# Attention scores from two float32r parts on two 64-row halves of the array, instead of three bf16 parts on 96 rows

**Profile.** The page is one execution under the profiler, slowest core; times in us unless marked ns, Lnnn a source line. Parts: engine busy times, 40 slices in busy tenths (PEclk is TensorE's granted clock), DMA queues, the critical chain, the costliest instruction groups (busy, mean ns, idle before and its releaser), DMA issues.

```text
span 979.9 us, 22631 instructions
## 1 busy us (share of the span) xinstructions
PE 910.7 (93%) x6626; PEld 458.1 (47%) x6626; DVE 685.0 (70%) x1253; ACT 619.1 (63%) x1236; POOL 244.5 (25%) x460
## 2 busy tenths in 40 slices
PE   2986778999998999999989999999999999999988
PEld 2743566734443444344434444444444443344456
DVE  2387204688877887678767876787778887888545
ACT  2254310278777877677767776777787766777651
POOL 7313200122322232223222322233221222212210
PEclk8997979999999999999999999999999999999999
DMA  8385897166435654375336543664466533562102
GB/s 279 108 249 158 203 200 187 45 88 98 63 73 83 104 70 73 67 102 69 73 65 103 85 64 59 103 89 60 73 89 99 99 49 65 84 98 54 45 18 80
DMA packets 61368, 94.90 MB, mean 97 GB/s; under 512 B 20436, under 2 KB 46312, under 8 KB 58984
## 3 DMA queue, kind: packets, MB, share of 16 engines
q1 hardware_dynamic: 54632, 75.09, 44.3%
q0 software_dynamic: 4032, 14.68, 5.5%
q10 hardware_dynamic: 2624, 4.19, 1.3%
HBM read 72.36 MB, written 20.71 MB: 95 GB/s over the span
## 4 chain that ended last, share of the span: by engine, by line
PE 84%; DVE 4%; issue 4%; ACT 4%; DMA 3%; SPq 1%; POOL 0%; ACTq 0%; DVEq 0%; POOLq 0%
PE ps L1042 23%; PE ps L1027 21%; PE ps L1011 21%; PE ps L951 6%; PE ps L1014 4%; PE ps L1101 3%; PE ps L1059 2%; DMA work<-in_L_ffn_w 2%; PE ps L1070 2%; PE ps L936 1%; DVE qst L783 1%; PE ps L1048 1%; ACT work L691 1%; DVE hn L756 1%; ACT qst L639 1%
## 5 line engine op out<-in xcount | busy, mean ns | idle before, releaser
L835 DVE TENSOR_REDUCE mx<-ps 128x1 f32<-128x512 f32 (+3 forms) x912 | 553.2, 656 | 166.7 <-PE ps L1011 85.0
L691 ACT ACTIVATE work<-ps 128x512 f32<-128x512 f32 (+1 forms) x960 | 485.8, 556 | 201.8 <-PE ps L1027 195.1
L1011 PE MATMUL ps<-kst,qst 96*128 96x512 bf16 (+3 forms) x1152 | 323.2, 331 | 3.6 <-issue 3.6
L1027 PE MATMUL ps<-qst,kst 99*128 99x512 bf16 (+3 forms) x1152 | 312.8, 330 | 10.5 <-ACT work L691 10.0
L1042 PE MATMUL ps<-work,vst 128*32 128x512 f32 (+3 forms) x2304 | 246.2, 499 | 0.8 <-ACT cT L672 0.4
L585 POOL TENSOR_SCALAR_AFFINE_SELECT work<-work 128x512 f32<-128x512 f32 x192 | 121.8, 634 | 469.9 <-ACT work L691 469.9
L1011 PEld LDWEIGHTS ps<-kst,qst 96*128 96x128 bf16 x1152 | 112.5, 98 | 131.5 <-DVE mx L835 67.5
L1027 PEld LDWEIGHTS ps<-qst,kst 99*128 99x128 bf16 x1152 | 102.2, 98 | 147.2 <-ACT work L691 97.7
L1014 PE MATMUL ps<-mask_r,mask_l 128*128 128x128 bf16 x768 | 150.0, 222 | 0.0
L1014 PEld LDWEIGHTS ps<-mask_r,mask_l 128*128 128x128 bf16 x768 | 76.2, 99 | 23.3 <-issue 0.8
L1042 PEld LDWEIGHTS ps<-work,vst 128*32 128x32 f32 x2304 | 45.6, 108 | 84.7 <-issue 49.7
(11 more groups left out here) (93 smaller groups left out, 524.2 us busy)
## 6 DMA issues: line engine op xcount, KB each, us to landing
qst<-q_parts SPq DMA_DIRECT2D x144, 128.0 KB, 6.5
kst<-k_parts SPq DMA_DIRECT2D x144, 128.0 KB, 7.0
work<-in_L_ffn_w POOLq DMA_DIRECT2D x12, 1024.0 KB, 12.1
vst<-v_ones SPq DMA_DIRECT2D x24, 512.0 KB, 10.5
q_parts<-qT SPq DMA_DIRECT2D x48, 128.0 KB, 3.4
work<-in_L_ffn_w ACTq DMA_DIRECT2D x4, 1024.0 KB, 10.2
v_ones<-vt SPq DMA_DIRECT2D x16, 256.0 KB, 3.7
q_parts<-qst SPq DMA_DIRECT2D x16, 192.0 KB, 2.8
```

Of the source, the lines that this page charges most:

```text
L691: act.activation(dst, src, ACT.Exp).then_inc(exp_done, 1)
L835: dve.tensor_reduce(mx[:, heads[0]:heads[-1] + 1, i, half], src, AX.X, ALU.max).then_inc(nat_used, 1)
L1011: last = pe.matmul(o, qst[0:KS, s.u, q0:q0 + P], kst[0:KS, s.u, S * a + k0:S * a + k0 + w], start=True, stop=not diag)
L1027: last = pe.matmul(ps[:, ST_BANK + s.bank(NC, ch), x_h * w:(x_h + 1) * w], kst[0:KM, s.u, S * a + P * j:S * a + P * (j + 1)], qst[0:KM, s. ...
```

**Timings so far.**

| | before |
|---|---|
| median of 3 runs | 984.35 us (981.96 to 986.95) |
| profiled execution, span | 979.9 us |
| TensorE busy | 910.7 us (93%) |
| VectorE busy | 685.0 us (70%) |
| ScalarE busy | 619.1 us (63%) |
| chain that ended last, share of TensorE | 84% |
| one attention step | 32.4 us (17 steps from 300 to 850 us, by the 34 context copies of L672) |

**Reference program.**

```python
h = take(tok_W, x)                                   # (2, 1024, 256)
qkv = layernorm(h) @ Wqkv_w.T + Wqkv_b               # q, k, v: (2, 1024, 16, 16)
mask = triu(full((S, S), -10000.0), 1)
context = q
for _ in range(3):
    scores = einsum('bthd,bshd->bhts', context, k * 0.25) + mask
    context = einsum('bhts,bshd->bthd', softmax(scores), v)
h = h + context.reshape(B, S, 256) @ out_w.T + out_b
z = layernorm(h)
h = h + sum over 8 experts e of (z @ w1[e]) @ w2[e]
```

**Change tried.** Queries, keys and the maximum are split in two float32r parts, and three products of parts stand in 48 rows (50 with the maximum). Heads 0 and 1 of a group stand on rows 0 to 63, heads 2 and 3 on rows 64 to 127, and the tiles of one head go in the order 0, 2, 1, 3. The causal mask, one bf16 product over 128 rows, becomes two over 64 rows. The splits lose their middle part: one ScalarE copy and one GpSimd subtraction per split step, and one each of ScalarE and VectorE per projection tile. Query transposes are 8 in float32 instead of 16 in bf16. Bytes of a stack in DRAM and on chip stay as they were. The 128-wide tiles of rows 0 and 4 share tiles in another grouping; there are still 38 nat tiles.

```diff
-KS = 96
-KM = 99
+HP = 64
+KS = 48
+KM = 50
...
 for _i in range(TB):
+    if _i == 0:
+        NAT += [[(_a, _r, 512 * (_r // 4), P, True) for _a in (_p, _p + 1) for _r in (0, 4)] for _p in (0, 2)]
+        continue
     for _c in range(1 if _i < 4 else 2):
         _w = P * (_i + 1) if _i < 4 else (512 if _c == 0 else P * (_i - 3))
-        _nh = 4 if _w == 128 else 2 if _w == 256 else 1
-        for _h in range(0, HG, _nh):
-            NAT.append((_i, _c, list(range(_h, _h + _nh)), 512 * _c, _w, _i < 4 or _c == 1))
+        _diag = _i < 4 or _c == 1
+        if _w == 128:
+            continue
+        for _heads in ([0, 1], [2, 3]) if _w == 256 else ([0], [2], [1], [3]):
+            NAT.append([(_a, _i, 512 * _c, _w, _diag) for _a in _heads])
...
     if w > 256:
-        return [[0], [1], [2], [3]], 512
+        return [[0], [2], [1], [3]], 512
     return [[0, 1], [2, 3]], w
...
-    B B A mid V A B A B A
-    B A low parts0 B A B qt0 B
+    B B A V A B A B A
+    B A parts0 B A B qt0 B
...
-PIECES_Q = (0, 1, 2, 0, 1, 0)
-PIECES_K = (0, 0, 0, 1, 1, 2)
+PIECES_Q = (0, 1, 0)
+PIECES_K = (0, 0, 1)
...
-        qst = sb("qst", [P, 3, HG * S], BF16)
-        kst = sb("kst", [P, 3, HG * S], BF16)
+        qst = sb("qst", [P, 3, 2 * S], F32R)
+        kst = sb("kst", [P, 3, 2 * S], F32R)
...
             def row_scores(s, c):
...
-                for x_h, a in enumerate(heads):
-                    q0 = 2048 * (i // 4) + 512 * a + P * (i % 4)
-                    o = ps[:, NAT_BANK + s.bank(NN, c), x_h * w:(x_h + 1) * w]
-                    last = pe.matmul(o, qst[0:KS, s.u, q0:q0 + P],
-                                     kst[0:KS, s.u, S * a + k0:S * a + k0 + w], start=True, stop=not diag)
+                for x, (a, i, k0, w, diag) in enumerate(NAT[c]):
+                    at, of = HP * (a // 2), a % 2
+                    q0 = S * (i // 4) + 512 * of + P * (i % 4)
+                    o = ps[:, NAT_BANK + s.bank(NN, c), x * w:(x + 1) * w]
+                    last = pe.matmul(o, qst[at:at + KS, s.u, q0:q0 + P],
+                                     kst[at:at + KS, s.u, S * of + k0:S * of + k0 + w], start=True, stop=not diag)
                     if diag:
-                        last = pe.matmul(o[:, w - P:w], mask_l[:], mask_r[:], start=False, stop=True)
+                        for half in range(2):
+                            last = pe.matmul(o[:, w - P:w], mask_l[at:at + HP, half, :], mask_r[at:at + HP, half, :],
+                                             start=False, stop=(half == 1))
                 last.then_inc(nat_ready, 1)
...
-                for x_h, a in enumerate(chunks[ci]):
-                    t0 = 2048 * T + 512 * a + off
+                for x_h, a in enumerate(chunks[ci]):
+                    at, of = HP * (a // 2), a % 2
+                    t0 = S * T + 512 * of + off
                     last = pe.matmul(ps[:, ST_BANK + s.bank(NC, ch), x_h * w:(x_h + 1) * w],
-                                     kst[0:KM, s.u, S * a + P * j:S * a + P * (j + 1)],
-                                     qst[0:KM, s.u, t0:t0 + w], start=True, stop=True)
+                                     kst[at:at + KM, s.u, S * of + P * j:S * of + P * (j + 1)],
+                                     qst[at:at + KM, s.u, t0:t0 + w], start=True, stop=True)
...
-                for j in range(TB):
-                    last = pe.transpose(misc_bf[0:rows, P * j:P * (j + 1)],
-                                        qn[:, j].rearrange("p a r -> p (a r)")[:, cols], identb[:])
+                for j in range(4):
+                    last = pe.transpose(misc[:, P * j:P * (j + 1)],
+                                        qn[:, 4 * half + j].rearrange("p a r -> p (a r)"), identf[:])
```

More of the change, by code:

```diff
@@ L32 @@
 BF16 = mybir.dt.bfloat16
+F32R = mybir.dt.float32r
 I32 = mybir.dt.int32
@@ L135 @@
 PLAN = plan_step()
-NAT_HALF = sum(c[0] < 4 for c in NAT)
+NAT_HALF = sum(c[0][1] < 4 for c in NAT)
 def plan_experts():
@@ L228, in sem @@
             return ctx.enter_context(nc.semaphore(name))
-        q_d = nc.dram_tensor("q_parts", [BG, 3, 2, GW, 512], BF16, kind="Internal").ap()
-        k_d = nc.dram_tensor("k_parts", [BG, 3, GW, S], BF16, kind="Internal").ap()
+        q_d = nc.dram_tensor("q_parts", [BG, 2, 2, GW, 512], F32, kind="Internal").ap()
+        k_d = nc.dram_tensor("k_parts", [BG, 2, GW, S], F32, kind="Internal").ap()
         v_d = nc.dram_tensor("v_ones", [BG, P, TB, 2 * GW], F32, kind="Internal").ap()
@@ L276, in layer @@
         negm = sb("negm", [P, 2, HG * 4], F32)
[L277 to L280, removed]
+        msp = sb("msp", [P, 2, 2, HG * 4], F32R)
+        mrow = sb("mrow", [32, 2, P], F32)
         rden = sb("rden", [P, 16], F32)
[L282 to L286, removed]
+        turn = sb("turn", [P, 4096], F32)
+        cT = turn[:, 0:1024].rearrange("p (T t) -> p T t", T=2)
+        cn = turn[:, 1024:1536].rearrange("p (j d h) -> p j d h", j=TB, d=HD)
+        qn = turn[:, 1536:2560].rearrange("p (j a r) -> p j a r", j=TB, a=2)
+        qT = turn[:, 2560:3584]
+        parts = [turn[:, 1024 * r:1024 * (r + 1)].rearrange("p (a n) -> p a n", a=2) for r in range(4)]
+        xs = [vst[:, r].rearrange("p j h d -> p (j h d)")[:, 0:512] for r in range(3)]
+        qst_w, kst_w = qst[:].bitcast(F32), kst[:].bitcast(F32)
         w1b = work[:, 0:4096].rearrange("p (u k n) -> p u k n", u=2, k=2)
@@ L387, in _ @@
             sp.dma_start(own[:], out_w.rearrange("(m p) c -> p m c", p=P)).then_inc(in_w, 16)
+            sp.wait_ge(consts, 3)
+            for t in (mask_l, mask_r):
+                for half in range(2):
+                    to = slice(HP * half, HP * half + HP)
+                    sp.dma_start(t[to, 1, :], t[HP * (1 - half):HP * (2 - half), 0, :]).then_inc(masks_turned, 16)
             sp.dma_start(bias_v[:], bqkv[2 * D:3 * D].partition_broadcast(P)).then_inc(in_b, 16)
@@ L398, in _ @@
                         at = GROUPS * b + 2 * (m % 2) + g
-                        dst = q_d[at, :, half] if m < 2 else k_d[at, :, :, 512 * half:512 * half + 512]
+                        dst = q_d[at, half] if m < 2 else k_d[at, :, :, 512 * half:512 * half + 512]
                         sp.dma_start(dst.rearrange("a r t -> r a t"),
@@ L409, in _ @@
                 sp.wait_ge(vt_out[r], 16 * 4)
+            sp.wait_ge(ones_set, 2)
             def load(s):
@@ L414, in load @@
                 for k, (pq, pk) in enumerate(zip(PIECES_Q, PIECES_K)):
-                    rows = slice(k * HD, (k + 1) * HD)
-                    sp.dma_start(qst[rows, s.u, :].rearrange("p (T c) -> p T c", T=2), q_d[at, pq].rearrange("T (d h) t -> d T (h t)", h=HG)).then_inc(stack_in[s.u], 16)
-                    sp.dma_start(kst[rows, s.u, :], k_d[at, pk].rearrange("(d h) t -> d (h t)", h=HG)).then_inc(stack_in[s.u], 16)
+                    q_of = q_d[at, :, pq].rearrange("T (d p h) t -> p d T (h t)", p=2, h=2)
+                    k_of = k_d[at, pk].rearrange("(d p h) t -> p d (h t)", p=2, h=2)
+                    for p in range(2):
+                        rows = slice(HP * p + k * HD, HP * p + (k + 1) * HD)
+                        sp.dma_start(qst_w[rows, s.u, :].rearrange("p (T c) -> p T c", T=2),
+                                     q_of[p]).then_inc(stack_in[s.u], 16)
+                        sp.dma_start(kst_w[rows, s.u, :], k_of[p]).then_inc(stack_in[s.u], 16)
                 sp.dma_start(vst[:, s.u].rearrange("p j h d -> p (j h d)"),
@@ L423, in max_to_stack @@
                 sp.wait_ge(max_rows, 2 * s.n + T + 1)
-                for a in range(3):
-                    dst = qst[KS + a:KS + a + 1, s.u, 2048 * T:2048 * (T + 1)].rearrange("p (r t) -> p r t", t=P)
-                    sp.dma_start(dst, mrow[16 * a:16 * a + 16, T, :]).then_inc(max_in[T], 16)
+                for a in range(2):
+                    for p in range(2):
+                        row = HP * p + KS + a
+                        dst = qst_w[row:row + 1, s.u, S * T:S * (T + 1)].rearrange("p (r t) -> p r t", t=P)
+                        sp.dma_start(dst, mrow[16 * a + 8 * p:16 * a + 8 * p + 8, T, :]).then_inc(max_in[T], 16)
             def context_out(s):
                 sp.wait_ge(ctx_ready, 2 * s.n + 2)
-                sp.dma_start(c_d[s.n % BG], cn[:].rearrange("p j d h -> p (j d h)")).then_inc(scratch[s.u], 16)
+                sp.dma_start(c_d[s.n % BG], cn.rearrange("p j d h -> p (j d h)")).then_inc(scratch[s.u], 16)
                 sp.sem_inc(scratch[s.u], 16 * (CWRITES - 1))
@@ L458, in step @@
                 if has_split:
[L459 to L465, removed]
+                    for T in range(2):
+                        sp.wait_ge(q_rows, 2 * c.n + T + 1)
+                        sp.dma_start(q_d[at, T].rearrange("a r t -> (a r) t"),
+                                     qT[:, 512 * T:512 * T + 512]).then_inc(scratch[c.u], 16)
                 if has_next:
@@ L524, in _ @@
```

(43 more changed lines are left out.)

70 lines of the change are left out of this document (24 added, 46 removed).

**Effect.** The edit cost 4.5% of the run time.

The changed kernel takes 1,030.82 us (median of 5 runs, 1,024.59 to 1,055.91) against 984.14 us (median of 5): ratio 1.0447, interval 1.0406 to 1.0488, slower by 46.7 us. The kernel before runs at 0.967 to 0.974.

A forecast was written before the change was run, and what follows sets the result against it. TensorE was taken to bound the attention steps; per step 5.3 us off the scores, less masks 1.0, weight loads 1.5 and transposes 0.7, nets about 2.1 us, 50 us over 24 steps: 935 us, between 885 and 1,040.

The forecast's parts named there:

- The forecast gain of 50 us: Attention steps: net about 2.1 us a step over 24 steps, 50 us in all, well above VectorE's floor.
- the gain needs float32r at the pace of bf16 and neighbours that overlap: Score matmuls, 15.8 us a step: condition for the gain; adjacent ones not always on different halves, so 5.3 us off.
- The prediction took 5.3 us a step off for this: Score matmuls of a step: a third of 15.8 us saved by overlap of neighbours on different halves.
- forecast 1.0: Mask products of a step: doubled, +0.06 x 32 = 1.9 us, half overlapped, so +1.0 us.
- forecast 0.7: Query transposes and drains in float32: +0.7 us a step.
- 2.1 us was forecast: Net gain of an attention step, after masks, longer weight loads (+1.5 us) and transposes are set against the 5.3 us.
- The strongest way to the other side: Score matmuls: float32r at half pace or exposed weight loads; step +3 to 5 us, about 1,080 us; chance of slower 0.27.

**Why the prediction was wrong: the clock was left out, and the overlap paid for its weight loads.**

The change made the kernel 4.5% slower (1,030.8 us against 984.1 us) where 935 us was forecast. Two steps of the prediction failed. The forecast gain of 50 us, from neighbouring matmuls that overlap, did not come. And a loss came for which the prediction has no term, most of it from TensorE's clock.

**The main cause of the loss is TensorE's clock.** Its granted clock falls to half (1.2 GHz) more often and for longer: the mean is 0.93 to 0.94 in the runs near the median and 0.97 before. The price can be read from two steps of the profiled execution that had no half clock before. They had 42.9 and 15.1 us of it and took 17.3 and 6.4 us longer, so about 0.41 us is lost for each microsecond at half. A mean clock of 0.93 over 1,028 us is about 140 us at half clock, 80 us more than the 60 us before; times 0.41 that is some 33 of the 46.7 us. This is an estimate from those rows.

**Why the clock falls.** A score matmul of the changed kernel has 48 or 50 rows of the array at work, 96 or 99 before, and the old number is reached only while two halves overlap. One run parts the rows from everything else: with 14 rows of zeros added to each half, and no column, weight load, order or instruction changed in the stream of matmuls, the kernel took 1,011.6 us, and its time at half clock went from about 140 to about 107 us (by the mean clocks). So rows at work are a cause, shown for 19 of the 47 us (16 by the ratios to the kernel before). Taking overlap away by the order of heads 0, 1, 2, 3 gave 1,175.5 us and 393 us at half clock.

Two stronger runs do not part rows from gaps. The kernel before with 48 rows in its score matmuls took 1,698.7 us with the clock at half for 1,412 us, and the changed kernel with one mask product over 128 rows took 1,682.8 us. In both, each mask product switches between about 48 and 128 rows, and each switch costs 0.10 us in which no column starts, an estimate of 6.4 us a step in the first. They show that a thin stream falls to half clock. They do not show how much of it is the rows.

The traces also show where the half-clock stretches begin. Five times TensorE comes to the turn of its loop and stands still, and a half-clock stretch often begins within 2 us of the end of such a gap:

| kernel | gap of TensorE at the five turns, us | half clock behind it, us |
|---|---|---|
| before (in three turns two gaps each) | 2.7; 1.5 + 0.9; 1.6 + 1.1; 1.5 + 0.9; 1.5 | 0, 6.8, 3.4, 6.8, 0 |
| before, with the longer code | 2.6, 2.4, 2.4, 2.2, 2.5 | 0, 0, 0, 6.8, 6.8 |
| changed, rows filled to 62 and 64 | 2.6, 3.1, 3.3, 3.1, 2.0 | 13.7, 6.8, 13.7, 13.7, 13.7 |
| changed | 2.6, 3.3, 3.1, 3.2, 2.3 | 17.1, 17.1, 17.1, 17.1, 44.4 |
| changed, heads in the order 0, 1, 2, 3 | 2.0, 2.1, 2.6, 2.5, 2.5 | 37.5, 51.2, 37.5, 95.6, 54.6 |

The gaps are much alike and the stretches behind them are not. Not every gap has a stretch behind it, but where there is one it lasts the longer the thinner the stream is. (The row of the changed kernel is from its profile, in which the clock is 0.898, not 0.93.) One line of the changed kernel, with the gap before it and what ended it:

```profile
547.25 0.47 PE L990 MATMUL ps<-kst,qst 48*128 48x128 f32 x1 [3.12 <-issue]
```

Within such a stretch, and in the kernel with 48 rows at half clock, TensorE counts as busy for 34.00 of 34 us, so this busy time alone does not keep the clock. The Trainium skill, "TensorE: Matmul & The Clock Gate", section "What's actually happening", says that the clock gate is set "based on how busy the PE has been recently". By that rule the rows of zeros should have changed nothing, since the time in which matmuls run is the same; the clock rose from 0.93 to 0.95, and the measurement decides.

**The step "the gain needs float32r at the pace of bf16 and neighbours that overlap" was right in mechanism and wrong in size.** Float32r does stream at the pace of bf16: 256 more columns take 0.11 us more with either. Matmuls on different halves do start within 3 to 7 ns of each other. But the next matmul on the same half starts 0.33 us after a 512-column one, not 0.22 us: some 110 ns stand open between them each time. Pairs then cost 0.33 us for two instead of 0.44 us, but a single one costs 0.33 us instead of 0.22 us. The prediction took 5.3 us a step off for this. Summing over two full-clock steps the time by which each matmul moves the end of the stream forward, the scores cost 32.4 us after and 34.2 us before, 0.9 us less a step. The masks took 0.4 us more a step (forecast 1.0) and the transposes 0.4 us more (forecast 0.7); the value matmuls took the same 9.4 us. Together almost nothing is left: 30.6 us a step at full clock against 30.7 us, where 2.1 us was forecast. In the last round, which has no transposes of queries, the step is even 0.7 us longer.

That the open 110 ns come with the type and not with the halves was shown with bf16 score matmuls of 32 rows on the same two halves, where the second pair starts 0.22 to 0.23 us after the first. The weight loads last 205 ns in the changed kernel and 98 ns before. The Trainium skill, the same page, section "Weight-path perf modes — Fast Weight Load (FWL) and DoubleRow", says that the fast load is on for 128 weights and an input type that is not FP32. The traces agree, with 98 ns for bf16 and 204 ns for float32 in the kernel before; the page does not name float32r, which is loaded here at the slow pace.

**The strongest way to the other side was named with the wrong price.** It was weight loads that bind and do not overlap, at 3 to 5 us a step, 1,080 us. The loads are exposed, but the overlap pays for them. The profile before said that TensorE ran at full clock with all 34 us busy, and the prediction took that for granted for a stream with half the rows.

**The rival that fell, in part.** The changed kernel's loop body of three steps is longer (1,943 against 1,799 instructions), and the branch at its five turns takes 3.6 to 4.7 us, where before four of five took 0.2 us. With 48 counting instructions a step added to the kernel before, its body had 1,943 instructions as well and its branch took 3.5 to 3.9 us, and it took 980.4 us, ratio 0.9986: nothing, since TensorE had waited there for ScalarE already. So longer code alone is not the cause. In the changed kernel, though, the half-clock stretches stand behind the gaps that this branch makes, and whether a shorter body with the same rows in flight would save some of them was not tried.

**What stays open.** Some 14 us of the 46.7 are not the clock by this estimate. In the profiled execution 3.5 us lie in the five full-clock steps of the last round, 2.3 us in the front part and about 4 us in the last step; the rest was not traced to a place. With the rows filled up 28.5 us of loss remain. There the five steps with a turn of the loop take 22 us more together than before (36.9 to 40.2 us each against 32.1 to 36.3), the front part 4.7 us and the last step 3.6 us. Nor was it tried how many rows are enough, or how much the gaps at switches of rows weigh beside the rows.

**What to carry to other kernels.**

Packing two small contractions on two parts of the array halves the rows of each matmul, and a stream that is always busy can still lose its clock by that: look at the granted clock of the packed stream, above all behind gaps, and try to fill the rows up (zeros did some good here) or keep neighbours overlapping. Do not put a product over all rows between products of a part: each switch cost 0.10 us here. Before giving a matmul a 4-byte type at the pace of bf16, look at its weight load: each change of weights on the same part costs some 110 ns here, half of a 512-column matmul. And compare steps at one level of the clock first: here they were equal in two of three rounds, which sent the search for the loss elsewhere at once.

**What the hardware showed that was not expected.**

- The kernel before with 48 instead of 96 and 99 rows in its score matmuls: clock 0.585 instead of 0.970, 1,698.7 us instead of 982.6 us, with TensorE counted busy for 34.00 of 34 us.
- After gaps of 2.0 to 3.3 us at the turns of the loop the clock was at half for 0 to 6.8 us in a stream of 96 and 99 rows, for 7 to 14 us with 62 and 64 rows in halves, for 17 us or more with 48 and 50, and for 37 us or more with less overlap.
- A 128-row product in a stream of 32-row bf16 matmuls starts 0.15 us after a 128-column one, and the next 0.17 us after it, where products of one kind of tile follow at 0.06 us. Both at full clock; timeline of the kernel with bf16 halves:

```profile
264.38 0.22 PE L1012 MATMUL ps<-kst,qst 32*128 32x128 bf16 x1
264.53 0.23 PE L1015 MATMUL ps<-mask_r,mask_l 128*128 128x128 bf16 x1
264.70 0.23 PE L1012 MATMUL ps<-kst,qst 32*128 32x128 bf16 x1
```

- The branch of a TensorE loop body of 1,943 instructions took 3.3 to 4.7 us at each of its turns, with 16 KB instruction transfers all along. With 1,799 or 1,751 it mostly took 0.2 us, but 3.95 us at the first turn of the kernel before, 3.76 us at the fifth with one mask product, and 3.4 to 5.1 us at three turns with bf16 halves.
